# A graph layer's setup and main stage as one program per engine, with the destination logits, the run search and the masks of the setup rearranged

## What was changed

Setup and main stage become one program per engine, with no meeting of the engines between them; the tensors of both stages share three memory blocks. Weight loads go through ScalarE's DMA queue, in a layout made on the host. The feature table begins as soon as its own weights and the first third of the norm factors are there; the destination logits, before a stage of their own ahead of the table, are made in ten groups of three tiles inside feature tiles 1 to 10. The search compares one node tile at a time and counts in the same instruction. The shift of the first edges by one node, before two DMAs, is two matmuls. In the pieces the mask for the scans and the relation masks are written to PSUM, and the product and the sum over relations become one copy and seven predicated copies. GpSimd goes on to the gathers of the main stage when all table stores have landed. The main stage's weights load during the pieces.

```diff
+        rows_mem = sb("rows_mem", [P, SLOTS * CHUNK_COLS * ROW], f32, held)
+        work = sb("work", [P, (SLOTS + 1) * CHUNK_COLS * P + 2 * 3 * INNER + 6 * INNER + 2 * INNER], f32, held)
+        misc = sb("misc", [P, 8 * DIM], f32, held)
+        ONEHOT_AT, WQKV_AT = 0, (SLOTS + 1) * CHUNK_COLS * P
+        KV_AT = WQKV_AT + 2 * 3 * INNER
+        WQT_AT = KV_AT + 6 * INNER
+
+        conv = view(rows_mem, 0, [P, 2, LOGITS, HEAD_COLS])
+        table = view(rows_mem, 2 * LOGITS * HEAD_COLS, [P, 2, RELS, ROW])
+        XN_AT = 2 * LOGITS * HEAD_COLS + 2 * RELS * ROW
+        xn_f = view(rows_mem, XN_AT, [P, 2, DIM])
+        xt_f = view(rows_mem, XN_AT + 2 * DIM, [P, 2, 2, P])
+        xn_e = view(rows_mem, XN_AT + 4 * DIM, [P, ER_TILES, DIM])
+        xt_e = view(rows_mem, XN_AT + (4 + ER_TILES) * DIM, [P, ER_TILES, 2, P])
...
+            def search_rows(lo, hi):
+
+                for t in range(lo, hi):
+                    dve.wait_ge(setup_done, done[0] - 1)
+                    dve.tensor_scalar(row_junk[:, t % 2], row_first, node_id[:, t:t + 1], None, ALU.is_lt, ALU.add,
+                                      accum_out=row_of[:, t:t + 1]).then_inc(setup_done, 1)
                     done[0] += 1
...
+            def rows_to_gather(j):
+                ts = slice(j * PART_TILES, (j + 1) * PART_TILES)
+                then(dve.tensor_scalar(row_of[:, ts], row_of[:, ts], -1.0, 0.0, ALU.add, ALU.max))
+                then(dve.tensor_copy(row_idx[:, ts], row_of[:, ts]))
+                marks["rows %d" % j] = done[0]
...
-                    then(dve.tensor_tensor(lower_row, row_first[:].unsqueeze(1).to_broadcast([P, HALF, SEARCH_ROWS]),
-                                           node_id[:, ts].unsqueeze(2).to_broadcast([P, HALF, SEARCH_ROWS]), ALU.is_lt))
-                    then(dve.tensor_reduce(row_of[:, ts], lower_row, AX.X, ALU.add))
-                    then(dve.tensor_scalar(row_of[:, ts], row_of[:, ts], -1.0, 0.0, ALU.add, ALU.max))
-                    then(dve.tensor_copy(row_idx[:, ts], row_of[:, ts]))
...
+            then(dve.memset(zeros, 0.0))
+            marks["zeros"] = done[0]
+            dve.wait_ge(const_ready, 8)
+            dve.wait_ge(row_first_in, 16)
+            then(dve.tensor_copy(row_first, row_first_i))
+            search_rows(0, EARLY_SEARCH)
+
+            dve.wait_ge(x_in[0], 16)
+            stats(0, PART_TILES)
+            marks["variance 0"] = done[0]
+            dve.wait_ge(attn_in[0], 16)
+            for k in range(2):
+                dve.wait_ge(conv_in[k], 16)
+                then(dve.tensor_tensor(prod, conv[:, k, :, 0:HEAD_DIM], attn[:, 0], ALU.mult))
+                then(dve.tensor_reduce(conv[:, k, :, HEAD_DIM], prod, AX.X, ALU.add))
+                if k == 0:
+                    norm_factors(0, PART_TILES, 1)
+            marks["src weights"] = done[0]
+            dve.wait_ge(attn_in[1], 16)
+            for k in range(2):
+                then(dve.tensor_tensor(prod, conv[:, k, :, 0:HEAD_DIM], attn[:, 1], ALU.mult))
+                then(dve.tensor_reduce(conv_er[:, k], prod, AX.X, ALU.add))
+            marks["dst weights"] = done[0]
+
+            dve.wait_ge(x_in[1], 16)
+            dve.wait_ge(x_in[2], 16)
+            stats(PART_TILES, NODE_TILES)
+            marks["variance 1"] = done[0]
+            search_rows(EARLY_SEARCH, PART_TILES)
+            rows_to_gather(0)
+            norm_factors(PART_TILES, NODE_TILES, 2)
+            for j in range(1, X_PARTS):
+                search_rows(j * PART_TILES, (j + 1) * PART_TILES)
+                rows_to_gather(j)
...
+            dve.wait_ge(shift_psum, 1)
+            then(dve.scalar_tensor_tensor(absent[:], psum[:, KIND_BANK, 0:NODE_TILES], -0.5, first_f[:], ALU.add, ALU.is_lt))
...
-                sp.dma_start(next_first[0:P - 1, :], first_f[1:P, :]).then_inc(firsts_shifted, 16)
-                sp.dma_start(next_first[P - 1:P, 0:NODE_TILES - 1], first_f[0:1, 1:NODE_TILES]).then_inc(firsts_shifted, 16)
...
-                    dve.tensor_tensor(kind_is[:], kind_f[:, part].unsqueeze(2).to_broadcast([P, PIECE, RELS]),
-                                      kind_no[:].unsqueeze(1).to_broadcast([P, PIECE, RELS]), ALU.is_equal)
-                    dve.wait_ge(piece_in[z], 16 * (i // 2 + 1))
-                    for j in range(LOGITS):
-                        last = dve.tensor_tensor_scan(out=piece[:, :, j], data0=keep[:, part], data1=piece[:, :, j],
-                                                      initial=carry[:, j:j + 1], op0=ALU.mult, op1=ALU.add)
-                    then(last)
-                    dve.tensor_copy(carry[:], piece[:, PIECE - 1, :])
-
-                    then(dve.tensor_tensor(picked.rearrange("p e (r h) -> p e r h", h=HEADS), piece.rearrange("p e (r h) -> p e r h", h=HEADS),
-                                           kind_is[:].unsqueeze(3).to_broadcast([P, PIECE, RELS, HEADS]), ALU.mult))
-                    marks["piece %d" % i] = done[0]
-                    if i >= 2:
-                        dve.wait_ge(piece_stored[z], 16 * (i // 2))
-                    dve.tensor_reduce(edge_er[:, z], picked.rearrange("p e (r h) -> p e h r", h=HEADS), AX.X, ALU.add).then_inc(piece_done, 1)
...
+            dve.wait_ge(logit_ready, ER_GROUPS)
+            dve.wait_ge(start_in, 16)
+            then(dve.tensor_copy(carry[:], start[:]))
+            keep_now = psum[:, KEEP_BANK, 0:PIECE]
+            low = psum[:, KEEP_BANK, PIECE:LOW_KINDS * PIECE].rearrange("p (r e) -> p r e", e=PIECE)
+            high = psum[:, KIND_BANK, 0:(RELS - LOW_KINDS) * PIECE].rearrange("p (r e) -> p r e", e=PIECE)
+            for i in range(PIECES):
+                z = i % 2
+                piece = pieces[:, z].rearrange("p (e j) -> p e j", j=LOGITS)
+                by_kind = pieces[:, z].rearrange("p (e r h) -> p e r h", r=RELS, h=HEADS)
+                part = slice(i * PIECE, (i + 1) * PIECE)
+
+                dve.tensor_copy(keep_now, keep[:, part])
+                for kinds, lo, hi in ((low, 1, LOW_KINDS), (high, LOW_KINDS, RELS)):
+                    ins = dve.tensor_tensor(kinds, kind_f[:, part].unsqueeze(1).to_broadcast([P, hi - lo, PIECE]),
+                                            kind_no[:, lo:hi].unsqueeze(2).to_broadcast([P, hi - lo, PIECE]), ALU.is_equal)
+                then(ins)
+                dve.wait_ge(piece_in[z], 16 * (i // 2 + 1))
+                for j in range(LOGITS):
+                    last = dve.tensor_tensor_scan(out=piece[:, :, j], data0=keep_now, data1=piece[:, :, j],
+                                                  initial=carry[:, j:j + 1], op0=ALU.mult, op1=ALU.add)
+                then(last)
+                dve.tensor_copy(carry[:], piece[:, PIECE - 1, :])
+
+                if i >= 2:
+                    dve.wait_ge(piece_stored[z], 16 * (i // 2))
+                then(dve.tensor_copy(edge_er[:, z], by_kind[:, :, 0]))
+                for r in range(1, RELS):
+                    is_kind = low[:, r - 1] if r < LOW_KINDS else high[:, r - LOW_KINDS]
+                    ins = dve.copy_predicated(edge_er[:, z], is_kind.bitcast(i32).unsqueeze(2).to_broadcast([P, PIECE, HEADS]), by_kind[:, :, r])
+                    if r < RELS - 1:
+                        then(ins)
+                ins.then_inc(piece_done, 1)
...
+                if i == 1:
+                    main_loads(sp)
...
+            pool.wait_ge(zeroed, 16)
+            pool.wait_ge(logit_ready, ER_GROUPS)
+            pool.wait_ge(setup_done, marks["scatter"])
+            for t in range(NODE_TILES):
+                pool.indirect_dma_start(out=heads_of_runs, out_offset=bass.IndirectOffsetOnAxis(ap=scatter_idx[:, t:t + 1], axis=0),
+                                        in_=er_all[:, t], in_offset=None,
+                                        bounds_check=EDGES_PAD - 1, oob_is_err=False).then_inc(scattered, 16)
+            pool.wait_ge(logits_stored, 16)
+            pool.indirect_dma_start(out=start[:], out_offset=None, in_=dst_logits,
+                                    in_offset=bass.IndirectOffsetOnAxis(ap=start_idx[:], axis=0),
+                                    bounds_check=NODES_PAD - 1, oob_is_err=True).then_inc(start_in, 16)
+            for u in range(2):
+                pool.wait_ge(store[u], 16 * (NODE_TILES // 2) + 16)
...
+            def tile(t, u, round_, ahead, er_now=None, er_next=None, root_now=False):
+                if ahead:
+                    norm(t + 1, 1 - u)
+
+                act.wait_ge(store[u], round_ * 16 + 16)
+                for r in range(RELS):
+                    act.wait_ge(feat_psum, RELS * t + r + 1)
+                    nc.scalar.copy(table[:, u, r], psum[:, 2 + r % 4, 0:ROW]).then_inc(feat_ready, 1)
+                    if r == 2 and er_now is not None:
+                        er_evacuate(er_now)
+                    if r == RELS // 2 and ahead:
+                        evacuate(t + 1, 1 - u)
+                    if r == 5 and root_now:
```

(198 more changed lines are left out.)

480 lines of the change are left out of this document (161 added, 319 removed).

## The program it belongs to

```python
xn = _layernorm(x, axis=-1)
feat_all = jnp.einsum('ni,rhid->rnhd', inputs, conv_weights)
feat_src_e = feat_all[edge_type, edge_src]
feat_dst_e = feat_all[edge_type, edge_dst]
el = jnp.sum(feat_src_e * attn_l[edge_type], axis=-1)
er = jnp.sum(feat_dst_e * attn_r[edge_type], axis=-1)
e = jax.nn.leaky_relu(el + er, negative_slope=LEAKY_SLOPE)
m = jax.ops.segment_max(e, edge_dst, num_segments=N_NODES)
ex = jnp.exp(e - m[edge_dst])
denom = jax.ops.segment_sum(ex, edge_dst, num_segments=N_NODES)
alpha = ex / denom[edge_dst]
h = jax.ops.segment_sum(alpha[..., None] * feat_src_e, edge_dst, num_segments=N_NODES)
...
x = x + h + mixer(xn)
x = x + ffn(_layernorm(x, axis=-1))
```

## Baseline

| | us |
|---|---|
| median of three runs | 1957.88 |
| profiled execution | 1952.4 (span 1950.6) |
| TensorE busy | 1574.5 (81%) |
| VectorE busy | 1347.8 (69%) |
| GpSimd busy | 974.7 (50%) |
| ScalarE busy | 513.9 (26%) |

### Its profile

The page is one execution under the profiler, slowest core; times in us unless marked ns, Lnnn a source line. Parts: engine busy times, 40 slices in busy tenths (PEclk is TensorE's granted clock), DMA queues, the critical chain, the costliest instruction groups (busy, mean ns, idle before and its releaser), DMA issues. The chain is left out here.

```text
span 1950.6 us, 24464 instructions
## 1 busy us (share of the span) xinstructions
PE 1574.5 (81%) x6584; PEld 1128.7 (58%) x6585; DVE 1347.8 (69%) x2596; ACT 513.9 (26%) x1325; POOL 974.7 (50%) x1019
## 2 busy tenths in 40 slices
PE   1999990037778878889898889988898998699998
PEld 1888880024545555556565666666665676466665
DVE  8521999966666666767666776756665665574996
ACT  2544540012222222222223322211111110232222
POOL 3506000077777777777777777766766763000000
PEclk9899995568989888889999989999999998899999
DMA  9995652144344343433433433333333331101000
GB/s 313 298 271 194 249 234 101 49 147 109 107 107 108 105 107 101 108 104 105 108 103 105 109 102 104 106 98 85 102 95 97 101 92 34 46 1 40 27 27 26
DMA packets 93140, 220.53 MB, mean 113 GB/s; under 512 B 30606, under 2 KB 55997, under 8 KB 87469
## 3 DMA queue, kind: packets, MB, share of 16 engines
q0 software_dynamic: 47552, 130.52, 24.8%
q1 hardware_dynamic: 41229, 57.64, 9.7%
q10 hardware_dynamic: 4320, 31.95, 4.2%
HBM read 165.83 MB, written 54.21 MB: 113 GB/s over the span
## 5 line engine op out<-in xcount | busy, mean ns | idle before, releaser
L603 POOL DMA_INDIRECT rows<-features,feat_idx x945 | 897.8, 950 | 549.3 <-issue 279.1
L959 PE MATMUL psum<-rows,onehot 128*128 128x260 f32 x2760 | 752.5, 415 | 88.4 <-DVE rows L697 48.7
L959 PEld LDWEIGHTS psum<-rows,onehot 128*128 128x128 f32 x2760 | 527.9, 202 | 232.6 <-DVE rows L697 70.6
L697 DVE TENSOR_TENSOR rows<-rows,psum 128x3900 f32<-128x3900 f32 x63 | 264.2, 4194 | 0.0
L478 PE MATMUL psum<-conv,xt 128*128 128x260 f32 x960 | 218.8, 386 | 2.8 <-ACT table L426 2.2
L711 DVE SCALAR_TENSOR_TENSOR onehot<-psum,block_base,dst_f 128x1920 f32<-128x1920 f32 x92 | 201.3, 2213 | 18.1 <-issue 18.1
L478 PEld LDWEIGHTS psum<-conv,xt 128*128 128x128 f32 x960 | 181.5, 192 | 31.1 <-ACT table L426 3.5
L652 DVE TENSOR_TENSOR lin<-rows,er 128x60 f32<-128x60 f32 x63 | 16.9, 267 | 208.6 <-DMA rows<-features,feat_idx 161.1
L1007 PE MATMUL psum<-wqkv,xtb 128*128 128x512 f32 x240 | 122.9, 637 | 4.5
L295 DVE TENSOR_TENSOR_SCAN pieces<-keep,carry,pieces 128x105 f32<-128x105 f32 x288 | 96.0, 415 | 41.0 <-DMA pieces<-heads_of_runs 41.0
L1278 PE MATMUL psum<-xft,w 128*128 128x384 f32 x320 | 109.4, 500 | 9.0 <-ACT hid L1236 8.4
(11 more groups left out here) (201 smaller groups left out, 1845.0 us busy)
## 6 DMA issues: line engine op xcount, KB each, us to landing
features<-table ACTq DMA_DIRECT2D x30, 1040.0 KB, 4.1
heads_of_runs<-zeros SPq DMA_DIRECT2D x1, 15120.0 KB, 112.7
pieces<-heads_of_runs SPq DMA_DIRECT2D x9, 1680.0 KB, 8.2
rows<-features,feat_idx POOLq DMA_INDIRECT x945
x_res<-in_x SPq DMA_DIRECT2D x3, 1280.0 KB, 9.0
out<-y_all SPq DMA_DIRECT2D x5, 640.0 KB
acc<-in_edges SPq DMA_DIRECT2D x1, 2362.5 KB, 16.7
w<-in_w SPq DMA_DIRECT2D x2, 1024.0 KB, 7.1
```

The lines of the kernel that those rows point to most:

```text
L603: pool.indirect_dma_start(out=rows[0:real, u, c], out_offset=None, in_=features, in_offset=bass.IndirectOffsetOnAxis(ap=feat_idx[0:real, n ...
L697: dve.tensor_tensor(row4, row4, hc(ex).rearrange("p h c -> p c h").unsqueeze(3).to_broadcast([P, CHUNK_COLS, HEADS, HEAD_COLS]), ALU.mult) ...
L959: last = nc.tensor.matmul(psum[:, bank, 0:ROW], onehot[:, z, c], rows[:, u, c], start=(c == 0), stop=(c == CHUNK_COLS - 1))
```

## Forecast, written ahead of the run

The prediction took VectorE's nine pieces to bound the setup and GpSimd's gather issue to hold the main stage. Pieces save 44 us, their later start costs 10, earlier gathers give 11: 45 us less, 1913 us, range 1888 to 1938.

## On the chip

The kernel now needs 3.3% less time.

The changed kernel takes 1892.22 us (median of 1887.27 to 1895.69) against 1957.84 (the median of four runs of the kernel before, one more than above). The medians lie 65.6 us apart; the ratio is 0.9673 with a 95% interval of 0.9654 to 0.9691, about 64 us less. The four runs lie in two pairs, 1887.3 and 1889.1, 1895.4 and 1895.7; the profiled execution, 1887.27 us with a span of 1885.2, is the fastest, so its main stage shows a few microseconds more gain than the median.

The account below looks back on a forecast made before the run.

Parts of the forecast that it names:

- What ends the setup: VectorE's pieces, not the table: End of the setup: VectorE's last instruction ends at 387.4 us, the feature table about a hundred microseconds earlier.
- Nine pieces save 44 us: VectorE's setup pieces: copies replace product and sum, a piece goes from about 21.5 to about 16.6 us, nine save 44.
- No gain from masks in PSUM: VectorE's scans in the pieces: they stay at 10.7 us a piece, with no gain expected from their mask in PSUM.
- The pieces start 10 us later because the logits come out of the table: Scatter ahead of the pieces: last logits near 155 us, scatter began near 144 before; gives back about 10 us.
- The table's earlier start is worth nothing by itself: Feature table in the setup: done about a hundred microseconds before VectorE, so starting it earlier gains nothing by itself.
- The fourth chunk's gathers start 48 us behind the pieces in place of 59: Start of the main stage: three chunks gathered ahead, the fourth waits for clearing and first chunk's sums; about 11 us gained.
- Behind the fourth chunk the sum has no term: Main stage after the fourth chunk's gathers: the forecast's sum, 44 - 10 + 11 = 45 us, counts no gain there.

## Looking back

### Why the prediction was right, and where its terms were off

The forecast was 45 us less, and the medians lie 65.6 us apart. The main cause is the pieces of the setup, VectorE's nine rounds that pick each edge's destination logit: product and sum over eight relations, 3.65 + 6.15 us a piece, became one copy and seven predicated copies, 0.58 + 4.6 us, and a piece went from 21.5 to 17.2 us. With only that put back, its masks in SBUF included, the kernel took 1939.1 us against 1892.2, and its nine pieces 40.3 us more. The second cause is the gathers that run ahead of the main stage: with them held until the pieces were done the kernel took 1908.1 us, and the fourth chunk's gathers came 12.6 us later.

The two put-backs come to 47 + 16 = 63 us, but that this nearly fills the difference is in part chance: the first number holds 4 us of a later start, not of the pieces, and both are taken from a median whose runs lie up to 8 us apart. Both at once were not put back. In the two profiles, which stand 65.4 us apart, the lead is 0.4 us at the first scan, 40.4 from the pieces, 14.8 from there to the fourth chunk's gathers, 6.7 more up to the last chunk's, and 3.1 from there to the tail. The last two, 10 us in all, no experiment explains.

Step by step:

- **What ends the setup: VectorE's pieces, not the table.** Right. The pieces end at 346.6 us in place of 387.4, 40.8 us of the lead, while the table's last store is already there at 276, when GpSimd begins to gather.
- **Nine pieces save 44 us.** The mechanism was right, and the term a little too large: 40.4 measured. The parts that the forecast named, 10.7 for the scans, 4.4 for the copies and 1.2 for the masks, add to 16.3 us a piece and not to the 16.6 that it went on with; measured were 10.7 + 5.26 + 1.24 = 17.2. What was too small is the copies: a predicated copy of 420 elements took 0.66 us from start to start where 0.55 was estimated, from the product's 1.09 ns per element (0.46 us) and 0.09 of fixed cost. The Trainium skill (VectorE: DVE Perf Modes, section on the TRN2 errata) gives (N + 151)/0.96 ns for an fp32 tensor_tensor add, found exact at 512 and 2048 elements. Carried over to the product's 3360 elements, an estimate, that is 3657 ns, and the trace has 3651. For 420 elements the same formula, an estimate since it is not stated for this instruction, gives 595 ns; the trace has a mean duration of 629 for the predicated copy. So the likely reason is a fixed part, paid seven times, that hardly shows in the long product; no run took copies of another length.
- **No gain from masks in PSUM.** Right, nearly: with the masks in SBUF a predicated copy took 631 ns in place of 629 and the 288 scans 96.1 us in place of 95.1. For GpSimd the place did matter: with the masks in SBUF the 45 gathers ahead of the main stage took 89.7 us in place of 56.2, which fitted into its idle time.
- **The pieces start 10 us later because the logits come out of the table.** This step failed; they start 0.4 us earlier. The small matmuls of the logits were taken to stretch the table tiles so far that the last logits come at 155 us. From a table start at 30 that leaves 125 us for the eleven tiles up to the last with logits; at the 7.2 us of a tile without logits they would take 79, so the forecast allowed some 45 us for ten groups. A tile takes 9.2 us with a group of logits, so the ten cost 20 us of TensorE. The last group's last matmul starts at 130.3 us, before the shift of the first edges at 139.5, and the scatter starts at 141.8 in place of 144.0. The kernel before also had a wait that the forecast named but did not price: 34.78 us for two small DMAs that shift the first edges by one node. The matmul form of that shift has 30.61 us of idle VectorE before it too, since it stands behind the table's twelfth tile. So one wait took the place of the other.
- **The table's earlier start is worth nothing by itself.** This was wrong. It is what pays for the logits: with the changed kernel's table begun 17.0 us later, the shift came 14.4 us, the first scan 14.7 us later and the kernel took 1913.6 us. The early table gave no gain at the start of the pieces, but without it most of that delay would have reached them.
- **The fourth chunk's gathers start 48 us behind the pieces in place of 59.** Right in kind: 45.2 in place of 60.0, so 14.8 us where 11 were forecast. The main stage goes for the most part at GpSimd's pace, 15 gathers of 1.25 us in 18.75 us, so that most of the lead at the fourth chunk stays: 12 to 13 us are left at the last chunk in three other runs whose gathers ran ahead. The Trainium skill (Perfetto Trace Analysis, section on the profiler window per engine type) says that such a DMA's window on GpSimd ends with the generation of its descriptors and not with the data; the trace is in line with that, as the next one follows 0.30 us behind it. With the gathers held back, the last chunk's first gather came 1226.2 us behind the pieces, as before the change (1226.6), so the missing meeting of the engines gained nothing else up to there. The meeting itself was small: the clearing of the accumulator starts 1.69 us behind the pieces, before 4.05.
- **Behind the fourth chunk the sum has no term.** It puts the gain there at nothing, and the profiles show 9.8 us: 6.7 up to the last chunk's first gather and 3.1 from there to the tail. The 6.7 are of the profiled run alone; three runs that share these gathers gained nothing there. The 3.1 are in every run without the meeting (58.9 to 59.4 us in place of 62.3), with the gathers held back too, and their cause is open.

So the range of 1888 to 1938 us held, near its lower end, because the largest term was nearly right. By the profiles the pieces gave 4 us less than forecast, their start 10 more, the fourth chunk 4 more, and what follows it 10 that the sum did not have. Open stays why the profiled run gains 21.5 us in the main stage and three runs with the same main stage 12 to 13.

### What to carry to other kernels

To pick one of eight values per element, a chain of predicated copies that each write only the result can beat a product over all eight with a strided sum; count the fixed part of each short instruction as well as its elements. When an engine that only issues gathers paces a long stage, most of the time by which its first gathers run ahead is kept to the end, but only as far as it has free slots: here it stood still for 59.6 us with three full ones. When an operand is moved, look at the rows of the other engines too: with VectorE's masks in SBUF one gather of GpSimd in each piece took 8.91 us in place of 0.95. And look for the wait that comes last before a stage after each change: work that was moved forward may only pay for work that was put in its way.

### What was not expected of the hardware

The sum over relations took 6.15 us for 3360 elements, 1.83 ns each, while another sum of the same engine, 2048 elements in 32 contiguous runs of 64, took 2.29 us, 1.12 ns each (the group of it in the changed kernel):

```profile
L253 DVE TENSOR_REDUCE rows_mem<-work 128x32 f32<-128x2048 f32 x2 | 4.6, 2288 | 0.1
```

The slow one reads eight elements per result at a distance of four. Whether the distance or the short runs make the difference was not tried; by the faster rate, an estimate, about 2.4 us of each old piece (6.15 us less 3360 x 1.12 ns) lay in it, more than half of the 4.3 us that a piece gained.

TensorE's granted clock is a mean of its two levels, 1.2 and 2.4 GHz. In the run with the old picking it was 0.66 of the higher one from 90 to 100 us, after ten microseconds in which the engine was busy for 9.22, and 1.00 all around; in the changed kernel it stayed at 1.00 there. The pieces of that run start 4.1 us later, and so does the table's tile behind the dip (0.7 us of that stood before it): what the clock costs there reaches the pieces, since the scatter waits behind twelve tiles of the table. What set off the dip is not known: in the changed kernel TensorE was busy for less of the same ten microseconds, 8.58, and the clock stayed.
